# Edge sums from feature-major attributes, with edge masks and counts made on 98 partitions and fewer, larger zero fills

## The chip, the cores and the metric

The kernel runs on one core of one Trainium2 chip. The metric is the device time of one execution in microseconds. Before the change it was 1322.37 us, the median of three runs (1321.51 to 1324.39).

## The reference

Two layers of a graph network run over 50,000 nodes of 128 features and 25,000 edges; `dst` is sorted, and denser at low node numbers (50000 times the square of a uniform number).

```python
# layer 0
sums   = segment_sum(edge_attr, dst, num_nodes)
counts = segment_sum(ones, dst, num_nodes)
agg    = sums / maximum(counts, 1)[:, None]
h      = relu(concat([x, agg]) @ W1 + b1)            # 256 -> 256
x      = layernorm(x + h @ W2 + b2)
# layer 1
q, k, v = split(x @ qkv_w.T + qkv_b)                 # gathered: q[dst], k[src], v[src]
w      = softmax over the edges of one dst of (q*k per head of 16) / 4
attn   = segment_sum(v * w, dst)
x      = layernorm(x + attn @ out_w.T + out_b)
```

## The kernel before

The kernel is written by hand with semaphores; each engine runs its own list in the order of the code, and no scheduler changes it. Edges are padded to 25,088 and go in 49 groups (`EG`) of 512; nodes go in 98 groups (`NG`) of 512. There are four parts in time.

**Setup.** SP loads `dst` as 128 rows of 196 edges, twice, the second one shifted by an edge (`cur_r`, `prev_r`). DVE compares them: `same` is 1 where an edge has the node of the edge before. From it come `reset` for layer 1 and, by a running maximum, the place of each segment's first edge and so the count and its reciprocal. `same`, `reset` and the reciprocal counts are stored in DRAM (L275, L276, L279); `same` comes back as a row for each edge group (L285) and the reciprocal counts come back turned by 128 (L291). DVE also makes scatter and gather indices, and the table `needs_i` that tells POOL and SP how much must have been scattered, stored or zeroed before a step (L722). ACT issues 13 fills of 512 KB that zero the scratch table (L491).

**Edge loop**, 49 groups. SP loads 256 KB of attributes into one of four slots, 512 bytes to a descriptor (L268). PE turns them into feature-major form (L969) and spreads the mask row over 128 partitions (L972); ACT copies the mask to SBUF (L513); DVE runs a scan, `state = mask * state + attribute` (L742), whose last value starts the next group's. PE turns the sums back (L980); DVE scales two of the four tiles by the reciprocal counts (L748), ACT the other two (L519). POOL scatters the rows of the last edge of each segment into the DRAM table, four indirect DMAs a group (L410); indices of all other edges are out of bounds and are skipped. ACT issues three 512 KB fills in every four groups, each only when the one four groups before has landed.

**Node loop**, 98 groups. SP loads node rows and the summed rows (L370, L361); `mean_load` waits until enough groups are scattered and enough is zeroed. PE turns them (L999), ACT and DVE split them into high and low parts (L534 and others), PE multiplies, and normalised rows are stored in the table and in `out`. POOL gathers the `dst` rows of layer 1 as they become ready (L417).

**Attention loop**, 49 groups: gathers of `src` rows, PE projections, DVE scans for the softmax, a scatter into `out`.

The order around the change is set by the code: PE does not begin the node loop before all means are made (`a_mean`, `a_mean_act`), and ACT does not evacuate the first node group (L534) before its list of edge-loop work and fills is through.

Of the kernel before, what the change touches and what calls it, by code (L numbers as in the profile page):

```python
# [21 lines left out]
EROW = EPAD // P  # L36
# [7 lines left out]
ZROWS = -(-NODES // (EG * P))  # L44
ZSTEP = P * ZROWS
ZFILLS = 3
ZFIRST = EG - 1 - EG // 4 * ZFILLS
# [3 lines left out]
LATE = 1  # L51


def build(nc, x, attr, dst_tile, next_tile, src_tile, dst_row, prev_row, first_dst, last_dst, w1, b1, w2, b2, qkv_wT, qkv_b, out_wT,
# [3 lines left out]
    same_d = nc.dram_tensor("same_scratch", (EPAD,), BF16).ap()  # L58
    reset_d = nc.dram_tensor("reset_scratch", (EPAD,), BF16).ap()
    rcount_d = nc.dram_tensor("rcount_scratch", (EPAD,), F32).ap()  # L60
# [3 lines left out]
    with ctx:  # L64
# [24 lines left out]
        zeros = sb("zeros", [P, 4 * P])  # L89
# [6 lines left out]
        start_row = sb("start_row", [1, P + 1])  # L96
        start_in = sb("start_in", [P, 1])
        needs = sb("needs", [P, 3])
        needs_i = sb("needs_i", [1, 3 * P], I32)
        need_scattered = needs_i[:, 0:NG]  # L100
        need_stored = needs_i[:, P:P + EG]
        need_zeroed = needs_i[:, 2 * P:2 * P + EG]
# [7 lines left out]
        attr_sb = sb("attr_sb", [P, 4, TILES, P])  # L110
# [4 lines left out]
        attr_tail = sb("attr_tail", [P, TILES, P])  # L115
# [22 lines left out]
        def lend(tensor, n, cols, dt=F32, parts=P):  # L138

            flat = tensor[:, :, :, :].rearrange("p a b c -> p (a b c)")[0:parts, n * EROW:n * EROW + cols]  # L140
            return flat if dt == F32 else flat.bitcast(dt)


        cur_r, prev_r = lend(hT, 0, EROW, I32), lend(hT, 1, EROW, I32)
        cur_rf, prev_rf, same_r = (lend(hT, n, EROW) for n in (2, 3, 4))
        edge_no_i = lend(hT, 5, EROW, I32)
        edge_no, first_r, start_r, count_r = (lend(hT, n, EROW) for n in (6, 7, 8, 9))
        rcount_r = lend(x1, 0, EROW)
        dst_i, next_i = lend(x1, 1, EROW, I32), lend(x1, 2, EROW, I32)
        dst_f, next_f, inner_f, scatter_f = (lend(x1, n, EROW) for n in (3, 4, 5, 6))  # L150
        first_i, first_f, first_c = lend(x1, 7, EG, I32, NG), lend(x1, 8, EG, parts=NG), lend(x1, 9, EG, parts=NG)
        edge_end_i, edge_end = lend(o2, 0, 1, I32), lend(o2, 1, 1)
        last_i, last_f = lend(o2, 2, 1, I32, EG), lend(o2, 3, 1, parts=EG)
        base_i, base_f, base_c = lend(o2, 4, NG, I32, EG), lend(o2, 5, NG, parts=EG), lend(o2, 6, NG, parts=EG)
        zbase_i, zbase_f, zbase_c = lend(o2, 7, EG, I32, EG), lend(o2, 8, EG, parts=EG), lend(o2, 9, EG, parts=EG)
        same_bf = sb("same_bf", [P, EROW], BF16)
        reset_bf = sb("reset_bf", [P, EROW], BF16)
        rcount_l = xn[0:ET // 2, 0, 0:2, :]
        same_sb = an[:, 3, :, :].rearrange("p j f -> p (j f)").bitcast(BF16).rearrange("p (a e) -> p a e", e=GROUP)
# [4 lines left out]
        xs = attr_sb  # L164
# [8 lines left out]
        mx = sb("mx", [P, 4, GROUP + 1])  # L173
        rden = sb("rden", [P, TILES, HEADS])
        z3, o3 = xn, an
        xd = sb("xd", [P, 2, GROUP])
        same_row = xd[0:1, :, :].rearrange("p a e -> p (a e)").bitcast(BF16).rearrange("p (a e) -> p a e", e=GROUP)
# [8 lines left out]
        names = """weights_in ident_in bias_row_in zero_first rows_in tiles_in attr_tail_in zeroed bias_out bias_in masks_out rcount_out rcount_in  # L186
            consts_set zeros_set iota_done gate_sp gate_dve setup_v setup_t setup_c gate
            a_T a_same a_scan a_back a_mean a_mean_act
# [5 lines left out]
        zero_out = [sem(f"zero_out{k}") for k in range(ZFILLS)]  # L194
        dst_in = [sem(f"dst_in{k}") for k in range(4)]
        same_in = [sem(f"same_in{k}") for k in range(4)]
# [45 lines left out]
        def node_zeros(g, k):  # L242

            per = ZSTEP // GROUP
            assert ZSTEP % GROUP == 0 and 4 % per == 0
            return g // per + 1 if isinstance(g, int) else (g - k) // per + k // per + 1
# [876 lines left out]
```

## Time and profile before

| what | value |
|---|---|
| median of the runs | 1322.37 us |
| span of the profiled execution, first to last instruction | 1316.5 us |
| PE busy | 1081.6 us (82%) |
| DVE busy | 1081.2 us (82%) |
| ACT busy | 917.1 us (70%) |
| POOL busy | 818.0 us (62%) |
| first node transposes on PE | 140.16 us |
| DMA moved | 193.89 MB, mean 147 GB/s |

The profile gives no time of the profiled execution other than its span. The median lies 5.9 us above it, for what lies ahead of the first instruction and behind the last. Times on the trace are counted from the first instruction. Busy shares are means over the four parts, which have different limits; a part is read by its own windows.

### The profile page before, as it was taken

Reading aid. Unit: us, or ns where it says so; the run is one execution under the profiler, and the core shown is the slowest. Engines: PE = TensorE matmul, PEld = TensorE weight load, DVE = VectorE, ACT = ScalarE, POOL = GpSimd, SP = SyncE. Lnnn points to the kernel's source line nnn. Section 1 sums busy time; section 2 is a strip of 40 time slices with the busy share of each in tenths; the row PEclk is TensorE's granted clock in tenths of the full one; section 3 lists DMA queues with packets and bytes.
Section 4 is the critical chain, followed back from the end, with each engine's and each line's share of the span. In section 5 each row is a group of like instructions: output and inputs, shape, how many; then the busy total and the mean of one; then the engine's idle time right before and its main releaser. Section 6 shows DMA issues by size and latency. Waiting matters only on the chain. (4 is left out here: it accounts for less than half of the span.)

```text
span 1316.5 us, 26379 instructions
## 1 busy us (share of the span) xinstructions
PE 1081.6 (82%) x5888; PEld 788.1 (60%) x5888; DVE 1081.2 (82%) x3658; ACT 917.1 (70%) x2055; POOL 818.0 (62%) x792
## 2 busy tenths in 40 slices
PE   1787899999999999999999188877777777777762
PEld 0555688888888888888888145544444444444442
DVE  3888488998989898898989379999888878887882
ACT  0555478898988889898889455676646665666582
POOL 0677777777777741221212664777777777777776
PEclk9888899999999999999999598999989998999885
DMA  7999567767777776665655321112111212222111
GB/s 264 342 328 330 179 180 219 223 213 230 221 230 230 229 216 184 196 190 186 197 184 176 110 51 43 36 45 46 50 52 51 56 53 55 55 56 56 49 41 36
DMA packets 145073, 193.89 MB, mean 147 GB/s; under 512 B 36459, under 2 KB 70744, under 8 KB 145018
## 3 DMA queue, kind: packets, MB, share of 16 engines
q1 hardware_dynamic: 105998, 123.63, 30.7%
q0 software_dynamic: 25088, 43.70, 12.0%
q10 hardware_dynamic: 13932, 26.02, 5.6%
q14 instruction: 43, 0.35, 0.1%
q8 instruction: 12, 0.20, 0.1%
HBM read 97.82 MB, written 102.96 MB: 153 GB/s over the span
## 5 line engine op out<-in xcount | busy, mean ns | idle before, releaser
L417 POOL DMA_INDIRECT rows<-table_scratch,gather_i x196 | 197.2, 1006 | 250.2 <-SPq L386 192.6
L417 POOL DMA_INDIRECT attr_sb<-table_scratch,src_idx x196 | 209.3, 1068 | 78.7 <-issue 74.7
L410 POOL DMA_INDIRECT out<-an,out_idx x196 | 216.3, 1104 | 64.7 <-issue 61.3
L410 POOL DMA_INDIRECT table_scratch<-rows,scatter_i x196 | 194.4, 992 | 97.1 <-issue 50.6
L1024 PE MATMUL bank<-w_sb,hT 128*128 128x128 f32 x1568 | 201.1, 281 | 0.0
L1024 PEld LDWEIGHTS bank<-w_sb,hT 128*128 128x128 f32 x1568 | 182.4, 191 | 22.2 <-issue 22.2
L550 ACT ACTIVATE o<-o,nb,rs 128x128 f32<-128x128 f32 x392 | 160.8, 487 | 0.0
L601 ACT ACTIVATE xT<-bank 128x512 f32<-128x512 f32 x49 | 29.3, 597 | 164.5 <-PE bank L1046 164.5
L565 ACT ACTIVATE hT<-bank,b_sb 128x512 f32<-128x512 f32 x196 | 122.4, 676 | 5.4 <-PE bank L1013 5.4
L557 ACT ACTIVATE x<-x,nb,rs 128x128 f32<-128x128 f32 x294 | 123.0, 486 | 2.6 <-DVE nb L779 2.6
L534 ACT ACTIVATE x_hi<-bank 128x512 fp32r<-128x512 f32 x98 | 58.6, 598 | 69.0 <-PE bank L999 69.0
L1043 PE MATMUL bank<-ident,attr_sb 128*128 128x128 f32 x196 | 32.9, 293 | 84.0 <-DMA attr_sb<-table_scratch,src_idx 84.0
L1043 PEld LDWEIGHTS bank<-ident,attr_sb 128*128 128x128 f32 x196 | 23.0, 146 | 119.8 <-DMA attr_sb<-table_scratch,src_idx 91.6
L1013 PE MATMUL bank<-x_hi,w_hi 128*128 128x512 f32 x196 | 85.1, 434 | 0.0
L794 DVE BATCH_NORM_STATS2 st<-x 128x6 f32<-128x128 f32 x392 | 84.7, 278 | 0.0
L813 DVE BATCH_NORM_STATS2 st<-o 128x6 f32<-128x128 f32 x392 | 82.2, 272 | 0.3
L593 ACT ACTIVATE an<-xn,nb,rs 128x128 f32<-128x128 f32 x196 | 80.2, 489 | 0.4 <-DVE nb L873 0.4
L894 DVE TENSOR_TENSOR xn<-bank,rows 128x512 f32<-128x512 f32 x49 | 33.9, 691 | 55.5 <-PE bank L1073 55.5
L1013 PE MATMUL bank<-a_hi,w_hi 128*128 128x512 f32 x196 | 77.1, 393 | 0.0
L1013 PE MATMUL bank<-x_hi,w_lo 128*128 128x512 f32 x196 | 76.9, 392 | 0.0
L742 DVE TENSOR_TENSOR_SCAN sumT<-an,sumT,bank 128x512 f32<-128x512 bf16 x48 | 61.3, 1277 | 18.5 <-ACT an L513 16.9
L776 DVE TENSOR_TENSOR x_lo<-bank,x_hi 128x512 fp32r<-128x512 f32 x98 | 67.6, 690 | 10.8 <-ACT x_hi L534 10.7
(157 smaller groups left out, 2868.2 us busy)
## 6 DMA issues: line engine op xcount, KB each, us to landing
table_scratch<-zeros ACTq DMA_DIRECT2D x49, 512.0 KB, 6.8
an<-table_scratch SPq DMA_DIRECT2D x98, 256.0 KB
xn<-x SPq DMA_DIRECT2D x98, 256.0 KB
table_scratch<-x SPq DMA_DIRECT2D x98, 256.0 KB
out<-o SPq DMA_DIRECT2D x98, 256.0 KB
attr_sb<-attr SPq DMA_DIRECT2D x48, 256.0 KB
reset_sb<-reset_scratch SPq DMA_DIRECT2D x49, 128.0 KB, 3.0
table_scratch<-rows,scatter_i POOLq DMA_INDIRECT x196
```

Of the source, the lines that this page charges most:

```text
L410: pool.indirect_dma_start(out=target, out_offset=bass.IndirectOffsetOnAxis(ap=index[:, j:j + 1], axis=0), in_=source(j), in_offset=None, b ...
L417: pool.indirect_dma_start(out=target(j), out_offset=None, in_=source, in_offset=bass.IndirectOffsetOnAxis(ap=index[:, j:j + 1], axis=0), b ...
L550: i = nc.scalar.activation(o2[:, m, j, :], o2[:, m, j, :], ACT.Identity, bias=nb2[:, m, j:j + 1], scale=rs2[:, m, j:j + 1])
L557: i = nc.scalar.activation(x1[:, m, j, :], x1[:, m, j, :], ACT.Identity, bias=nb1[:, m, j:j + 1], scale=rs1[:, m, j:j + 1])
L565: i = nc.scalar.activation(hT[:, m % 2, c, :], banks[2 + 2 * (m % 2) + c][:, :], ACT.Relu, bias=b1_sb[:, c:c + 1])
L593: i = nc.scalar.activation(o3[:, m, j, :], z3[:, m, j, :], ACT.Identity, bias=nb3[:, m, j:j + 1], scale=rs3[:, m, j:j + 1])
L742: V.tensor_tensor_scan(sumT[:, k, :], same_sb[:, k % 2, :], banks[k % 2][:, :], start, ALU.mult, ALU.add).then_inc(s["a_scan"], 1)
L776: V.tensor_tensor(x_lo[:, k % 2, :], banks[0][:, :], x_hi[:, k % 2, :], ALU.subtract)
L794: i = V.bn_stats(st1[:, kz % 2, j, :], x1[:, kz, j, :])
L813: i = V.bn_stats(st2[:, kr % 2, j, :], o2[:, kr, j, :])
L1013: i = T.matmul(bank[:, :], left, right[:, m % 2, :], start=(n == 0), stop=(n == 5))
L1024: i = T.matmul(bank[:, j * P:(j + 1) * P], hT[:, m % 2, c, j * P:(j + 1) * P], w2_sb[:, c, :], start=False, stop=(c == 1 and j == TILES - 1))
```

## The change

1. `dst` comes as 98 rows of 256 edges. The mask is no longer sent through DRAM: its 98 x 256 bf16 values stay in SBUF, and PE picks a row with a one-hot column of the identity (`pick_bf`), which also spreads it over 128 partitions: two matmuls of 256 columns a group. The scan reads the mask from PSUM; ACT's copy of it is gone.
2. The attributes come from the host turned by group, so that a load puts a feature on each partition with 2 KB runs, and the scan reads them from SBUF. PE's turning of them is gone, and so is the separate tail tile.
3. PE turns counts on chip, and DVE takes the reciprocal from PSUM. The first four scans stand between steps of the setup.
4. ACT scales all four tiles of a group (DVE scales none), and masks and back-transposes run up to four groups apart.
5. A fill is 1 MB, with 8 KB to a partition. Four go ahead of the loop, one in every fourth group (twelve), nine behind the loop; ACT waits for none of them to land. `need_zeroed` counts by three regions of the table, and POOL loads two registers a group where it loaded one.
6. The bias splitting goes from DVE to POOL; the first four node loads of `x` move into the edge loop (groups 20 to 23), the first four `mean_load` stand together behind it, and layer 1's first four index and reset loads move into the node loop.

```diff
+EROW = 2 * P
+ER = EPAD // EROW                     # 98
+ZROWS = 16
 ZSTEP = P * ZROWS
+ZNUM = -(-NODES // ZSTEP)             # 25
+ZREGIONS = (0, 2, 10, ZNUM)
+ZFIRST = 4
+ZPACE = 4
...
             def attr_load(g, k):
-                wait(sp, s["a_T"], g - 3)
+                wait(sp, s["a_scan"], g - 3)
-                sp.dma_start(attr_sb[:, k, :, :],
-                             attr[bass.ds(g * GROUP, GROUP), :].rearrange("(j p) f -> p j f", p=P))\
+                sp.dma_start(attr_sb[:, k, :], attrT[bass.ds(g, 1), :, :].rearrange("g p e -> (g p) e"))\
...
-                sp.wait_ge(s["zeroed"], node_zeros(g, k))
+                        if last_fill(node_base(g) + GROUP) > ZREGIONS[r]:
+                            sp.wait_ge(zero_out[r], region_zeroed(r))
...
-                    pool.wait_ge(s["zeroed"], pool.value_load(need_zeroed[:, g:g + 1], min_val=1, max_val=EG))
+                    pool.wait_ge(zero_out[0], region_zeroed(0))
+                    fills = [pool.value_load(need_zeroed[r - 1][:, g:g + 1], min_val=1, max_val=region_zeroed(r))
+                             for r in (1, 2)]
...
+            for z in range(ZFIRST):
+                zero_fill(z)
+            act.wait_ge(s["setup_v"], RCOUNT_MADE)
...
-                    for j in range(TILES // 2, TILES):
+                    for j in range(TILES):
...
+            for g in range(1, EG + 1):
+                mean_act(g, g % 4, g // 4)
+                if g % ZPACE == 0 and filled < ZNUM:
+                    zero_fill(filled)
+                    filled += 1
+            for z in range(filled, ZNUM):
+                zero_fill(z)
...
+            def sums(g, k, _=None):
+                dve.wait_ge(s["a_same"], g + 1)
+                dve.wait_ge(attr_in[k], slot_count(g, k, 16))
+                wait(dve, s["a_back"], g - 3)
+                wait(dve, s["a_scan"], g)
+                V.tensor_tensor_scan(sumT[:, k, :], banks[MASK_BANKS[k]][:, :], attr_sb[:, k, :], start,
+                                     ALU.mult, ALU.add).then_inc(s["a_scan"], 1)
...
+            def mask(g, k):
+                wait(pe, s["a_scan"], g - 3)
+                for half in range(2):
+                    i = T.matmul(banks[MASK_BANKS[k]][:, half * EROW:(half + 1) * EROW],
+                                 pick_bf[0:ER, bass.ds(g * 2 + half, 1)].to_broadcast((ER, P)), same_bf,
+                                 start=True, stop=True)
+                i.then_inc(s["a_same"], 1)
```

PE's list in the early groups of the edge loop before; banks 0 and 1 hold turned attributes, 4 and 5 the mask row, 2, 3, 6 and 7 the sums turned back.

```order
16 L969 MATMUL bank0<-ident,attr_sb 128x128 [waits a_scan,attr_in2]
17 L969 MATMUL bank0<-ident,attr_sb 128x128 x3
18 L972 MATMUL bank4<-xd,ones3 128x512 [waits same_in2]
19 L980 MATMUL bank3<-ident,sumT 128x128 [waits a_scan]
20 L980 MATMUL bank3<-ident,sumT 128x128
21 L980 MATMUL bank7<-ident,sumT 128x128 x2
```

The same place after; `hT` lends its memory to the mask rows and `o2` to the one-hot columns.

```order
17 L941 MATMUL bank3<-ident,sumT 128x128 x3
18 L910 MATMUL bank1<-hT,o2 128x256 [waits a_scan]
19 L910 MATMUL bank1<-hT,o2 128x256
20 L941 MATMUL bank2<-ident,sumT 128x128 [waits a_mean,a_scan]
21 L941 MATMUL bank2<-ident,sumT 128x128 x3
22 L910 MATMUL bank4<-hT,o2 128x256 [waits a_scan]
```

Four transposes a group are gone, and PE waits for no load in this loop.

ACT's list at the end of the edge loop before; L513 is the mask copy, L519 a mean, L534 the first evacuation of the node loop.

```order
99 L513 ACTIVATE an<-bank4 128x512
100 L519 ACTIVATE rows<-bank7,rcount_t 128x128 x2
101 L519 ACTIVATE rows<-bank6,rcount_t 128x128 x2
102 L534 ACTIVATE x_hi<-bank0 128x512
103 L535 ACTIVATE a_hi<-bank1 128x512
```

The same place after; L500 is a mean, L484 a fill of 1 MB from the zeros that `mx` lends, L487 the last one.

```order
68 L500 ACTIVATE rows<-bank3,rcount_t 128x128 x4
69 L484 DMA table_scratch<-mx 128x2048
70 L500 ACTIVATE rows<-bank2,rcount_t 128x128 x4
71 L484 DMA table_scratch<-mx 128x2048 x8
72 L487 DMA table_scratch<-mx 848x1x128
73 L518 ACTIVATE x_hi<-bank0 128x512
```

Nine DMA issues now stand between ACT's last mean and its first node evacuation.

## Rows read from the trace of the kernel before

**Rows 1.** The page's 40 slices: PE's busy tenths, granted clock, DMA share.
```profile
PE   1787899999999999999999188877777777777762
PEclk9888899999999999999999598999989998999885
DMA  7999567767777776665655321112111212222111
```

**Rows 2.** Windows: length, PE, PEld, DVE, ACT, POOL busy, PEclk, DMA share, GB/s.
```profile
50.00:130.00 80.00, 63.72 (x333) 43.73 (x331) 64.40 (x110) 44.33 (x112) 60.79 (x64) 0.83 1.02 328
300.00:500.00 200.00, 200.00 (x1256) 166.74 (x1256) 180.89 (x849) 179.05 (x441) 141.90 (x141) 1.00 0.73 225
```

**Rows 3.** DMA queues in 50:130: packets, MB, share of 16 engines.
```profile
q10 hardware_dynamic: 7433, 14.33, 52.0%
q1 hardware_dynamic: 19767, 9.80, 41.5%
q0 software_dynamic: 2027, 2.11, 8.3%
```

**Rows 4.** The scan by its line; waits of 36:136; PE's attribute transposes in 36:136.
```profile
L742 DVE TENSOR_TENSOR_SCAN sumT<-an,sumT,bank x48: 1269/1280/1281, 34.6 to 135.3; 128x512 f32<-128x512 bf16 x48
...
DVE sumT L742 <- ACT an L513: 16.9, 27, 1.3
...
L969 PE MATMUL bank<-ident,attr_sb 128*128 128x128 f32 x183 | 34.0, 318 | 0.0
```

**Rows 5.** Timeline of the setup: start, length, engine, line, what.
```profile
3.82 0.26 DVE L681 CAST hT<-hT 128x196 f32<-128x196 int32 x1 [1.59 <-DMA hT<-prev_row]
...
16.24 0.55 DVE L722 TENSOR_SCALAR needs_i<-bank 1x384 int32<-1x384 f32 x1 [0.96 <-PE bank L953]
...
33.25 1.22 DVE L742 TENSOR_TENSOR_SCAN sumT<-an,bank 128x512 f32<-128x512 bf16 x1 [13.58 <-ACT an L513]
34.58 1.28 DVE L742 TENSOR_TENSOR_SCAN sumT<-an,sumT,bank 128x512 f32<-128x512 bf16 x1
```

**Rows 6.** Timelines of ACT and PE in the edge loop, clock high and low.
```profile
39.73 0.62 ACT L519 ACTIVATE rows<-bank,rcount_t 128x128 f32<-128x128 f32 x2
...
102.69 0.65 PE L980 MATMUL bank<-ident,sumT 128*128 128x128 f32 x4 [0.64 <-DVE sumT L742]
...
114.49 0.60 PE L972 MATMUL bank<-xd,ones 1*128 1x512 bf16 x1
115.03 1.11 PE L980 MATMUL bank<-ident,sumT 128*128 128x128 f32 x4
```

**Rows 7.** Timeline from the edge loop's last means, and PE's last node products.
```profile
137.33 0.62 ACT L519 ACTIVATE rows<-bank,rcount_t 128x128 f32<-128x128 f32 x2 [1.29 <-PE bank L980]
...
140.16 1.09 PE L999 MATMUL bank<-ident,xn 128*128 128x128 f32 x4 [2.87 <-DMA xn<-x]
...
142.14 0.60 ACT L534 ACTIVATE x_hi<-bank 128x512 fp32r<-128x512 f32 x1 [4.19 <-PE bank L999]
...
722.14 2.05 PE L1024 MATMUL bank<-w_sb,hT 128*128 128x128 f32 x16
```

**Rows 8.** Fills: setup timeline of ACT's queue and SP's, then landings and later issues.
```profile
18.52 12.72 ACTq L491 DMA_DIRECT2D table_scratch<-zeros  x10
...
24.09 1.62 SPq L313 DMA_DIRECT2D b_sb<-b  x1
...
DMA to landing us min/median/max: 3.9/6.8/10.1
...
L491 ACTq DMA_DIRECT2D table_scratch<-zeros x35: 541/549/655, 35.7 to 131.9; - x35
```

**Rows 9.** POOL's scatters, gathers and register loads by line.
```profile
L410 POOL DMA_INDIRECT table_scratch<-rows,scatter_i x196: 967/972/1378, 39.2 to 292.0; - x196
L417 POOL DMA_INDIRECT rows<-table_scratch,gather_i x196: 991/997/1252, 295.7 to 745.6; - x196
...
L433 POOLq TENSOR_LOAD <-needs_i x49: 283/301/1523, 36.5 to 278.7; - x49
```

More of the change, by code:

```diff
@@ L146, in build @@
[L146 to L152, printed above, removed]
+        cur_r, prev_r = lend(hT, 0, EROW, I32, ER), lend(hT, 1, EROW, I32, ER)
@@ L344, in layer1_loads @@
                         .then_inc(out_idx_in[m], 16)
-            for g in range(4):
-                layer1_loads(g, g)
             sp.wait_ge(s["needs_made"], 1)
@@ new lines, in _ @@
+            sums(2, 2)
+            dve.wait_ge(s["setup_t"], 4)
+            then(V.reciprocal(rcount_t[:, :].rearrange("p (b c) -> p c b", c=2),
+                              banks[7][:, 0:2 * P].rearrange("p (c b) -> p c b", c=2)[:, :, 0:ER]))
+            assert done[0] == RCOUNT_MADE
+            dve.wait_ge(s["tiles_in"], 48)
+            then(V.tensor_tensor(inner_f, dst_i, next_i, ALU.is_equal))
+            then(V.scalar_tensor_tensor(scatter_i[:, :], inner_f, SKIP, dst_i, ALU.mult, ALU.add))
@@ L710, in _ @@
+            then(V.tensor_scalar(gather_i[:, :], dst_i, float(NODES - 1), None, ALU.min))
+            assert done[0] == TILES_MADE
+            then(V.tensor_scalar(reset_bf, same_bf, 2.0 * FAR, -FAR, ALU.mult, ALU.add))
+            assert done[0] == RESET_MADE
             dve.wait_ge(s["needs_in"], 32)
@@ L753, in _ @@
-            steps(dve, EG, 1, sums)
+            for r in (1, 2):
+                then(V.tensor_scalar(needs[0:EG, 1 + r:2 + r], last_f, float(ZREGIONS[r] * ZSTEP),
+                                     float(region_zeroed(r)), ALU.is_ge, ALU.mult))
+            assert done[0] == NEEDS_FOUND
+            sums(3, 3)
+            dve.wait_ge(s["setup_t"], 5)
+            V.tensor_scalar(needs_i[:, :], banks[6][0:1, 0:4 * P], 1.0, None, ALU.max).then_inc(s["needs_made"], 1)
+            steps(dve, EG, 0, sums, begin=4)
@@ L959, in _ @@
-            pe.wait_ge(s["attr_tail_in"], 32)
-            def edge_sums(g, k, _=None):
-                if inside(g, EG):
-                    last = isinstance(g, int) and g == EG - 1
-                    if not last:
-                        pe.wait_ge(attr_in[k], slot_count(g, k, 16))
-                    wait(pe, s["a_scan"], g - 1)
-                    for j in range(TILES):
-                        src = attr_tail[:, j, :] if last else attr_sb[:, k, j, :]
-                        T.transpose(banks[k % 2][:, j * P:(j + 1) * P], src, ident[:, :])
-                    pe.wait_ge(same_in[k], slot_count(g, k, 16))
-                    T.matmul(banks[4 + k % 2][:, :], ones3[0:1, :], same_row[:, k, :], start=True, stop=True)\
-                        .then_inc(s["a_T"], 1)
-                h, m = g - 1, (k - 1) % 4
+            pe.wait_ge(s["setup_v"], 7)
```

319 lines of the change are left out of this document (136 added, 183 removed).

## The prediction

> **What bounds the kernel now.** I read the page's slices first [rows 1]: after one thin slice PE runs at eight or nine tenths, then at nine through slice 22 (the node loop), then at seven or eight. The DMA engines stand at nine tenths only in slices 2 to 4, the edge loop. So the parts must be read apart.
>
> The node loop is PE's: 200.00 us busy in 200, at a granted clock of 1.00, which is 2.4 GHz, with the DMA at a share of 0.73 [rows 2]. It runs from PE's first node transposes at 140.16 to 724.2 [rows 7], 584.0 us for 98 groups, 5.96 each. The change gives PE nothing less to do here, and nothing in the attention loop behind it. What can move the end is when the node loop begins to flow, which is ACT's first `x_hi` at 142.14 [rows 7]. I take every microsecond of that as a microsecond of the whole, because PE has no slack behind it to win one back or to hide one.
>
> The stretch ahead has two pieces. The setup keeps DVE from its first scan until 33.25 [rows 5]; nearly all of the end of it is ACT issuing fills. Then 48 scans start from 34.6 to 135.3 [rows 4]: 100.7 / 47 = 2.14 us a group, though a scan takes 1.28. The windows name the limit: the DMA share is 1.02 in 50:130 [rows 2]. The queues give its parts [rows 3]: fills 52.0%, attributes 41.5%, scatters 8.3%, that is 1.11, 0.89 and 0.18 us of a 2.14 us group. It isn't a pure DMA limit: PE never waits for an attribute load (idle 0.0 at L969) and DVE waits 16.9 us for ACT's mask copy [rows 4]. Both limits lie together, near 2.1.
>
> **The change, part by part.**
>
> *Setup.* DVE's work from the first comparison to `needs_i` takes 3.82 to 16.8, 13.0 us [rows 5]. The new chain loses about nine copies and small steps of some 0.27 us (2.4 us; that's the 0.26 of the cast in rows 5), and gains four scans at 1.33 (the distance of 33.25 and 34.58 in rows 5), 5.3 us. The first scan waits for the identity, a POOL cast and the mask, which I put at 7 us, some 2 us of standing in DVE's chain; operands of 256 columns for 196 and the split of counts cost another 1 to 2. Together 3.8 + 13.0 - 2.4 + 5.3 + 2 + 1.5 = 23 us for the start of group 4, with four groups done. Bounds: 20 if nothing stands, 27 if the four first attribute loads, beside 4 MB of fills, land late. The DRAM trips are gone, and with them ACT's 12.72 us of fill issues ahead of the loop [rows 8]; only four fills are left there. The weights and attribute loads 4 to 7 are issued by then. In the bad stretch of before an SP issue took up to 1.62 us [rows 8]; twelve such would be 19 us from about 9 us on, 28: it's the same upper bound again, since four groups are in SBUF already.
>
> *A group of the loop*, four floors:
> - DVE: 1.33, the scan alone; its two means a group go to ACT. That the mask comes from PSUM and the attributes from SBUF is one PSUM operand as before, so I cost it at nothing.
> - ACT: two means take 0.62 [rows 6], so a pitch near 0.26 and four in 1.14; with a quarter of a 0.549 us issue [rows 8] and a wait, 1.4.
> - PE: four transposes and the mask, 0.65 + 0.4 at the high clock, 1.11 + 0.60 = 1.71 at the low one (1.2 GHz) [rows 6]. The mean grant was 0.83 [rows 2]. PE has less to do now, and could spend more time low.
> - DMA: 52.0% of 80 us on 16 engines over 7433 packets is 89.5 ns for a 2 KB packet [rows 3]. 256 KB are then 128 x 89.5 / 16 = 0.72 us. Attributes in 2 KB runs: 0.72 instead of 0.89. Fill, 256 KB a group instead of 384: 0.72 instead of 1.11, if 8 KB runs move at the rate of 2 KB ones. 1.43 us of work over the share of 1.018 - 0.083 that scatters leave is 1.53.
>
> The longest is 1.53, with PE at the low clock above it and a bursty 1 MB fill that no floor has in it. I take 1.65. Bounds: 1.42 (all floors but ACT's hidden, 8 KB runs faster) and 1.95 (PE low throughout and loads late). 45 groups give 74 us. Four `x` loads in the loop are 4 x 0.72 / 0.935 = 3 us. The last scan ends at 23 + 74 + 3 = 100; before it was 136.6.
>
> *Between the loops.* The last sums turn back (0.7) and four means follow (1.2): 102. PE can turn node group 0 at once, since its rows were loaded in the loop; the 2.87 us wait for `xn` [rows 7] is gone. But nine fill issues stand ahead of `x_hi` on ACT. At 0.549 each [rows 8] that is 5.0 us: 107, and I add 1 for a full DMA: 108. Against 142.1 this is 34 us less.
>
> *Behind it.* The 8.8 MB of late fills need 8.8 MB / 0.328 = 27 us at the loop's rate [rows 2], until about 135; the first node groups have their four slots loaded, and later loads are issued three groups, 18 us, ahead. Node loads wait for all fills only from group 17 on, some 100 us later. POOL's scatters of edge groups 31 and up wait for them too; at 4 x 1.30 = 5.2 us a group [rows 9] POOL comes to group 31 near 27 + 161 = 188. Nothing is late there. The second register load a group takes 0.3 us [rows 9] beside a POOL that stands on DMA instructions; uncovered it would cost 49 x 0.3 = 15 us of POOL's time. The gathers begin at 295.7, and 196 at 1.30 would end at 551; the last starts at 745.6 [rows 9], so POOL stands for some 190 us in the node loop, and again it costs nothing. Bias splitting on POOL is over before its first scatter.
>
> *Scatter against node loop.* This is the slack that shrinks. The node loop moves up by 34 us, the first scatter only from 39.2 to about 27. Node group 3 needs rows below 2048, 11 edge groups; with one more for the count, 39.2 + 12 x 5.2 = 101.6 before, for transposes near 155. That was 53 us of slack, and is now about 31.
>
> The sum is 1316.5 - 34 = 1282.5 of span. With the 5.9 us that the median lies above the span, 1288.
>
> **Rivals.**
>
> *The late fills hold ACT.* Ten fills took 12.72 us to issue in setup, 1.27 each where a free one takes 0.549, and one landed after 6.8 [rows 8]: 6.8 / 1.27 = 5.4 fills, some 2.8 MB, were in flight when the issuer was held. If that limit is of bytes, 6.0 MB of the last 8.8 must move before ACT is free, at 0.328 to 0.41 MB/us (1.27 us a fill) 15 to 18 us and not 5: about 12 more, 1300. If it's one of packets, 8 KB runs make eight packets an engine and fill, nine fills 72, under the 86 of 5.4 old fills of 16, and nothing is held. The trace can't tell these apart; 8 KB contiguous on both sides makes me take the second.
>
> *Attribute loads come late: slower than before.* The four slots are now freed by the scan itself. With a landing time L the pitch is (L + 0.38 + 1.28 + 0.1) / 4. From L = 7.9 us the pitch is 2.42 and the gain is gone. At the 10.1 us that the slowest fill took to land [rows 8] it is 2.97: 45 x 2.97 + 26 = 160 for the last scan, 60 us later than forecast, 1348. For it: 8 KB fill packets beside 2 KB load packets. Against it: the same four slots at 2.14 us left PE no idle time [rows 4], so L was under some 6.5 with more fills in flight; and a fill is there in only half the time.
> The Trainium skill ("DMA: Bandwidth & Descriptors", section on queues, rings and completion order) says that each engine takes turns between queues packet by packet, which would give a fill of 8 KB packets four times the bytes of a load while both run. No row before has 8 KB packets on a data queue. By that rule one load lands in each 3.4 us of fill, a stall of about a microsecond in every four groups, which is inside my 1.65 and not this rival.
>
> *Node loop waits for scatters.* If the loop ends at 85 and the scatter starts at 30, slack falls to some 13 us; it would need another 13 of POOL to bite, and would only return part of the gain: about 1285.
>
> *PE stays at the low clock*, 1.75 a group and a slower first node group: 1294. Part of the likeliest case's range.
>
> *The loop doesn't get shorter*: only if neither mask copy nor fill bytes held it. Then the earlier start alone is left (33 to 23 and four groups done, less the fills behind), near 1310.
>
> **How the numbers follow.** Forecast, 0.60: 1288, by its own terms 1275 (pitch 1.42, start 20) to 1302 (pitch 1.95). Fills hold ACT, 0.26: 1300. Loop not shorter, 0.05: 1310. Scatter waits, 0.03. Late loads, 0.06: a third of it ends within 0.2% of before, two thirds beyond. The range 1272 to 1311 leaves out the late loads and some of the sums of bad bounds. A measurement tells about 0.2% (2.6 us) from no change. Faster 0.93, same 0.03, slower 0.04.
>
> **What would show it.** The first node evacuation on ACT near 108; scans of 1.28 us at a pitch near 1.65 from about 23; the DMA share near 1.0 in the loop and fills at some 90 ns for each 2 KB; nine fill issues at about 0.55 us. Wrong would be: issues of over a microsecond behind the loop (first rival), DVE waiting on attribute loads for more than 1 us a group (second), PE idle in the first node groups with a wait of SP on scatters (third), or a node loop that no longer takes 584 us.

## The result, and the profile after

The changed kernel takes 1305.07 us, the median of four runs (1302.86 to 1306.23), beside 1322.65 us (1321.51 to 1324.39) for the kernel before on the same chip: a ratio of 0.987 [0.985, 0.989]. It is 17.6 us faster; 34 were forecast. Its profiled execution took 1305.95 us, 1.85 more than the span of 1304.1. Every run on record lies 1.8 to 1.9 us above its span. So of the 5.9 us that the forecast put between span and median some 4 must be that the profiled execution of before was faster than the median; the forecast of the gain doesn't use it.

The two spans differ by only 12.4 us. That lies in these two executions: from the start of PE's last node products to the end, where both kernels do the same, it is 1316.5 - 722.14 = 594.4 us before and 1304.1 - 704.68 = 599.4 after, and in the profiles of the experiments that stretch varies from 593.3 to 601.6 with no regard to the edit. So profiles are compared at the end of the node loop below, where the gain is 722.14 - 704.68 = 17.5.

The page's slices (PE's busy tenths, granted clock, DMA share):

```profile
PE   4675899999999999999996478888677777777762
PEclk8776899999999999999999698998998998989975
DMA  8999576677777766565654311111121112121111
```

Beside [rows 1], the node loop now begins in slice 4, and the DMA engines are full from the first slice on. Then the loop's DMA queues in 30:95 (packets, MB, share of 16 engines), the scan by its line, and DVE's wait in 20:130 (us, times, longest):

```profile
q1 hardware_dynamic: 5885, 10.72, 50.5%
q10 hardware_dynamic: 1296, 9.44, 37.7%
```

```profile
L661 DVE TENSOR_TENSOR_SCAN sumT<-bank,sumT,attr_sb x48: 1282/1283/1284, 10.1 to 100.5; 128x512 f32<-128x512 f32 x48
...
DVE sumT L661 <- DMA attr_sb<-attrT: 14.6, 13, 4.0
```

A fill packet now takes 37.7% of 65 us on 16 engines over 1296, 302 ns for 7.28 KB on average; a 2 KB attribute packet takes 89 ns. Per 1,000 bytes that is 41.5 ns, where the 2 KB fills of [rows 3] took 46.4, and the attribute loads take 49.0. Together they come out near the forecast's DMA floor. DVE's timeline at the start shows the first scan, the fourth, and the first of group 4:

```profile
8.58 1.22 DVE L661 TENSOR_TENSOR_SCAN sumT<-bank,attr_sb 128x512 f32<-128x512 f32 x1 [3.15 <-DMA attr_sb<-attrT]
...
18.21 1.28 DVE L661 TENSOR_TENSOR_SCAN sumT<-bank,sumT,attr_sb 128x512 f32<-128x512 f32 x1
...
24.46 2.70 DVE L661 TENSOR_TENSOR_SCAN sumT<-bank,sumT,attr_sb 128x512 f32<-128x512 f32 x2 [4.40 <-PE bank L941]
```

From 24.46 to 100.5 there are 44 steps of 1.73 us. Scans that wait for nothing follow each other at 1.4 us (two take 2.70), and the 14.6 us of waiting for attribute loads are the other 0.33 a step. Between the loops, ACT's timeline (ACTq is its DMA issues) is what differs from the forecast:

```profile
101.55 0.34 ACTq L484 DMA_DIRECT2D table_scratch<-mx  x1
...
102.97 0.34 ACTq L484 DMA_DIRECT2D table_scratch<-mx  x1
...
103.34 1.28 ACTq L484 DMA_DIRECT2D table_scratch<-mx  x1
103.47 0.62 ACT L500 ACTIVATE rows<-bank,rcount_t 128x128 f32<-128x128 f32 x2
104.66 8.17 ACTq L484 DMA_DIRECT2D table_scratch<-mx  x6
112.86 1.33 ACTq L487 DMA_DIRECT2D table_scratch<-mx  x1
114.23 0.60 ACT L518 ACTIVATE x_hi<-bank 128x512 fp32r<-128x512 f32 x1 [10.13 <-issue]
```

Two issues of a fill take 0.34 us, and then each takes about 1.3. `x_hi` of node group 0 comes at 114.23, 27.9 us before that of [rows 7]. At the end of the node loop only 17.5 are left. PE's transposes of node groups 0, 1, 4 and 12 and its last node products show where 10.4 us went:

```profile
104.15 1.12 PE L960 MATMUL bank<-ident,xn 128*128 128x128 f32 x4 [1.23 <-ACT rows L500]
...
116.30 1.09 PE L960 MATMUL bank<-ident,xn 128*128 128x128 f32 x4 [10.18 <-DVE a_lo L740]
...
139.18 1.11 PE L960 MATMUL bank<-ident,xn 128*128 128x128 f32 x4 [5.22 <-DMA xn<-x]
...
190.97 0.66 PE L960 MATMUL bank<-ident,xn 128*128 128x128 f32 x4 [1.85 <-DMA xn<-x]
...
704.68 2.05 PE L985 MATMUL bank<-w_sb,hT 128*128 128x128 f32 x16
```

Two loads of `x` are late. SP's timeline has them, with what it issued just ahead of the second:

```profile
128.84 0.33 SPq L276 DMA_DIRECT2D xn<-x  x1
...
181.59 0.60 SPq L303 DMA_DIRECT2D src_idx<-src_i  x1
182.29 0.63 SPq L306 DMA_DIRECT2D reset_sb<-reset_scratch  x1
...
186.61 0.53 SPq L306 DMA_DIRECT2D reset_sb<-reset_scratch  x1
187.26 0.36 SPq L276 DMA_DIRECT2D xn<-x  x1
```

The `x` load of group 4 isn't issued three groups ahead: its slot comes free when the rows of group 0, which has the same slot, have been read for the last time (`n_z`), 14.6 us behind `x_hi` of group 0. PE would want it at 134.0, so it has 5 us to land, and takes over 10. The kernel before gave it no more room: SP's issue and PE's transposes of group 4 there are

```profile
156.32 0.33 SPq L370 DMA_DIRECT2D xn<-x  x1
```

```profile
161.26 0.60 PE L999 MATMUL bank<-ident,xn 128*128 128x128 f32 x4
```

and no wait, at a DMA share of 0.54 in 156:161. What is new is what fills the DMA at that time. The windows of these microseconds (length; PE, PEld, DVE, ACT, POOL busy; clock, DMA share, GB/s) and the DMA queues of each:

```profile
104.00:130.00 26.00, 15.67 (x79) 13.24 (x80) 4.98 (x8) 6.83 (x13) 19.91 (x21) 0.68 1.01 392
...
128.00:134.00 6.00, 5.96 (x38) 4.76 (x36) 3.14 (x12) 2.35 (x4) 4.48 (x6) 1.00 0.89 199
134.00:140.00 6.00, 0.82 (x4) 0.83 (x5) 0.69 (x1) 0.00 (x0) 3.36 (x4) 0.80 0.92 239
```

```profile
q10 hardware_dynamic: 597, 1.05, 80.7%
...
q1 hardware_dynamic: 429, 0.80, 36.1%
q10 hardware_dynamic: 385, 0.19, 33.9%
```

In 128:134 the fill queue q10 has the engines, and SP's queue q1 has no row at all, though the load was issued at 128.84. In 134:140 both run; q10's 385 packets are of 512 bytes, from the last fill of 848 rows, at 0.339 x 96 us / 385 = 85 ns each. An attribute packet of that size took 27 ns before (41.5% of 1280 us over 19767, [rows 3]). The last fill has 864 such packets, 54 to an engine if all 16 share them, so I estimate 54 x 85 ns = 4.6 us of every engine for it. The queues don't share 134:140 evenly. In 134:136 they have

```profile
q10 hardware_dynamic: 278, 0.14, 70.2%
...
q1 hardware_dynamic: 27, 0.05, 6.4%
```

and in 136:138 q10 has 101 packets and q1 139: the load gets through as the small packets run out. SP itself was held too: its issues at 130.53 and 134.76 took 3.01 and 2.27 us, where 0.33 is usual.

The Trainium skill ("DMA: Bandwidth & Descriptors", section "Queues, rings and completion order") has each engine alternate between queues by packet, and means by a packet a run of descriptors, about 9 to 17 and at most 64. The profile counts every contiguous piece as a packet (a 1 MB fill is 128 of 8 KB), so by that rule an engine may finish its 54 small pieces of the last fill before it turns to the load. The counts above are in accord with that. They don't prove it: the trace doesn't name the engine of a packet, and POOL's queue q0 has 95 packets in 128:134, so other queues had some turns.

### The profile page after: what moved, and what is told of

The parts are those of the page before. It is cut to its first block and busy times, and to the rows that moved or that the text cites. A ratio compares the mean times of both kernels' runs of the same rounds, so it can differ in the third digit from the quotient of the medians.

```text
span 1304.1 us, 25654 instructions
## 1 busy us (share of the span) xinstructions
PE 1062.2 (81%) x5742; PEld 777.4 (60%) x5742; DVE 1053.8 (81%) x3543; ACT 913.9 (70%) x2104; POOL 826.3 (63%) x797
## 5 line engine op out<-in xcount | busy, mean ns | idle before, releaser
L383 POOL DMA_INDIRECT out<-an,out_idx x196 | 221.1, 1128 | 65.3 <-issue 62.2
L534 ACT ACTIVATE o<-o,nb,rs 128x128 f32<-128x128 f32 x392 | 160.8, 487 | 0.0
L1004 PE MATMUL bank<-ident,attr_sb 128*128 128x128 f32 x196 | 34.1, 301 | 81.7 <-DMA attr_sb<-table_scratch,src_idx 81.7
L661 DVE TENSOR_TENSOR_SCAN sumT<-bank,sumT,attr_sb 128x512 f32<-128x512 f32 x48 | 61.6, 1283 | 24.1 <-DMA attr_sb<-attrT 14.6
```

The costliest lines, as they stand in the source:

```text
L383: pool.indirect_dma_start(out=target, out_offset=bass.IndirectOffsetOnAxis(ap=index[:, j:j + 1], axis=0), in_=source(j), in_offset=None, b ...
L534: i = nc.scalar.activation(o2[:, m, j, :], o2[:, m, j, :], ACT.Identity, bias=nb2[:, m, j:j + 1], scale=rs2[:, m, j:j + 1])
L661: V.tensor_tensor_scan(sumT[:, k, :], banks[MASK_BANKS[k]][:, :], attr_sb[:, k, :], start, ALU.mult, ALU.add).then_inc(s["a_scan"], 1)
```

## The experiments

Ratios are to the kernel before, run on the same chip. "x_hi" is ACT's first node evacuation (114.2 in the changed kernel), "end" the start of PE's last node products or group of them (704.7).

**Late fills one at a time in the node loop.**

```diff
-            for z in range(filled, ZNUM):
-                zero_fill(z)
...
+            late = (0, 0, 1, 1, 2, 5, 7, 9, 11)
+
+            def node_act_fills(g, k, _=None):
+                node_act(g, k)
+                if isinstance(g, int):
+                    for n, at in enumerate(late):
+                        if at == g:
+                            zero_fill(filled + n)
```

> The changed kernel with its nine late fills moved off the place behind ACT's last mean: two each behind the first evacuations of node groups 0 and 1, one behind group 2, one each behind groups 5, 7, 9 and 11; bytes and everything else as in the changed kernel. Theory A (the late fills cost the missing time twice, first by holding ACT for 10.1 us at 104.1, then because node group 4's rows, issued at 128.84, land 10 us later, behind fill packets): ACT's first x_hi stands at 105 to 106 and not at 114.2, node group 4 waits 0 to 2 us and not 5.2, and the end of the node loop comes 13 to 17 us earlier, 1305.1 to about 1290. Rival B (the bytes alone count: 9 MB must pass before node group 4 can be loaded, whoever issues them): x_hi comes earlier, but the first node groups then wait for loads by the same amount, and the time stays within 3 us of 1305. Rival C (node group 4 is late because its slot comes free late, not because of fills): the 5.2 us wait stays whatever the fills do, and the gain is 9, 1296.

1293.85 us, 0.980 [0.977, 0.983]. x_hi 108.7, end 695.8. PE's timeline at node group 4, and ACT's two issues behind node group 0:

```profile
129.96 0.66 PE L967 MATMUL bank<-ident,xn 128*128 128x128 f32 x4 [1.63 <-DMA xn<-x]
...
108.73 0.82 ACTq L484 DMA_DIRECT2D table_scratch<-mx  x2
```

The issues take 0.41 us each, and group 4 waits 1.63 instead of 5.22. Of the 8.9 us gained, 5.5 lie ahead of x_hi, though the last scan started 2.5 us later in this execution (103.0), and 3.4 in the node loop. That is less than the 13 to 17 expected, but neither rival fits, since both terms fell. So the block of nine was the fault in both places.

**The same, from node group 5 on**: `late = (5, 6, 7, 8, 9, 10, 11, 12, 13)`.

> As the run before, but the nine fills stand one each behind node groups 5 to 13, none in the first five groups. Theory A: x_hi at 105, node group 4 waits nothing (its load lands in 4 to 5 us, in an empty DMA); each later fill of 8 KB packets beside a load with some 5 us of room costs 0 to 1.5 us a group, so 1286 to 1297. Rival B: the same bytes beside the node loop's own loads must be paid somewhere, nine groups of a 3 us stall, 1305 or more. Rival C: the group 4 wait of 5.2 us stays. A further risk of this form: POOL's scatters of edge groups 31 and up and the node loads from group 17 wait for the last fill, issued near 185 us; if that bites, POOL stands near 183 us and PE near group 17, some 5 to 10 us back.

1298.15 us, 0.983 [0.979, 0.986]; x_hi 109.9, end 703.3. Group 4 waits for nothing. But group 12 waits 7.14, where the fills now meet the eight loads for layer 1 that the change moved there, and the time is just above theory A's range. The block of fills is what makes group 4 wait; a cost reappears where fills meet other loads.

**Layer 1's first loads one group at a time.**

```diff
-                if isinstance(g, int) and g == 12:
-                    for q in range(4):
-                        layer1_loads(q, q)
+                if isinstance(g, int) and 11 <= g < 15:
+                    layer1_loads(g - 11, g - 11)
```

> The changed kernel with one edit: the four pairs of index and reset loads of the attention loop, issued together by SP ahead of the x load of node group 12 (181.6 to 187.1 in the trace), stand one pair each behind the summed-row loads of node steps 11 to 14. Theory A (the burst of eight issues makes the x load of group 12 5.7 us late and PE stands 1.85 us): that wait goes, PE's pitch of groups 11 to 12 falls from 7.9 to 5.9 us, the time falls by 2 us, to 1303. Rival (the wait there is from the scatters' or fills' DMA traffic, not from the order on SP): the pitch stays at 7.9 or the stall moves to a group beside it, 1305.

1302.66 us, 0.985 [0.982, 0.988], which overlaps the changed kernel. Its trace is clearer: the wait of group 12 is gone, that of group 4 stays at 5.60, and the end is 702.2, 2.5 us earlier (the wait of group 12 had cost 2.0).

**All fills in the loop**: `ZPACE = 2`.

> The changed kernel with a fill in every second group of the edge loop instead of every fourth: 21 fills are issued in the loop and none behind it. Theory A with a DMA-bound loop: 512 KB of fill and 256 KB of attributes a group are 2.15 us of DMA work, over 0.93 some 2.3 us a group against 1.7 now, so the last scan ends near 122 to 128 and not at 101.8, x_hi follows within 3 us, node group 4 waits nothing, and the sum is 1305 + 22 - 10 - 8 = about 1309. If bytes were free in the loop (an engine sets its pitch): last scan near 105, time 1288 to 1290. If the loop becomes worse than its bytes (attribute loads starve behind 8 KB packets): last scan beyond 135, time over 1317.

1312.11 us, 0.994 [0.992, 0.996]; last scan begins at 123.0, x_hi 128.7. Group 4 doesn't wait, but the loop pays for the bytes. In 30:95 the fill queue now has

```profile
q10 hardware_dynamic: 2088, 15.22, 58.8%
```

where it had 37.7%. Fills behind the loop are worth having (7 us by the medians); it's their bunching that costs.

**Both spreads together**: `late = (0, 0, 1, 2, 4, 5, 7, 8, 10)` and the loads at 11 to 14.

> Both edits that helped, with a finer choice of places: the nine late fills behind node groups 0 (two), 1, 2, 4, 5, 7, 8 and 10, and the attention loop's first index and reset loads one pair each at node steps 11 to 14. In the run with fills at 0, 0, 1, 1, 2, 5, 7, 9, 11 node group 4 still waited 1.63 us, behind five fills in 12 us, and groups 11 to 13 lost 0.6, 2.2 and 2.0 us where the last fill met the burst of eight issues. Theory A: with four fills before group 4 its wait falls under 1 us, and the loss at groups 11 to 13 goes, so 1294 - 4 to 5 = 1289 to 1290. Rival (any 9 MB in the first eleven node groups cost some 4 us, wherever they stand): 1293 to 1294.

1293.59 us, 0.979 [0.976, 0.981]; end 695.3. Group 4 waits for nothing, but group 12 (the expectation of `e9` calls it 13) waits 3.33 us, beside the last fill: in 168:180 its 864 packets took 34.1% of the engines for 0.43 MB. The time is the rival's.

**Run length of the late fills**, 2 KB in `e6`, 4 KB in `e10` (for fills 16 and up, not the last).

```diff
-                if base + ZSTEP <= NODES:
+                if z >= 16 and base + ZSTEP <= NODES:
+                    act.dma_start(table_d[base:base + ZSTEP, :].rearrange("(p a b) f -> p a (b f)", p=P, b=4),
+                                  zeros[:, 0:4 * P].unsqueeze(1).to_broadcast((P, ZROWS // 4, 4 * P)))\
```

> The changed kernel with one edit: the nine late fills are made of 2 KB runs (512 of them in a fill, where there were 128 of 8 KB); bytes, places and order stay. If the hold of ACT (nine issues, 1.3 us each once some stand in the queue, 10.1 us until x_hi) is a limit of packets in flight, the issues behind the third take 2.7 us each, the pace at which 1 MB drains, and x_hi comes at some 125, 10 us later; time about 1312. If it is a limit of bytes in flight or a fixed cost of an issue made right behind another, issues stay at 1.3 us and x_hi at 114. On node group 4: if 8 KB packets crowd out its 2 KB load packets in turns, the wait of 5.2 us shrinks to 2 or less with 2 KB fill packets (time 1302); if only the bytes ahead of it count, it stays at about 5 us (time 1305).

> The changed kernel, with the late fills still in a row, but those from number 16 on in 4 KB runs, where they were 8 KB. With 8 KB runs a late fill's issue took 1.28 to 1.36 us, with 2 KB runs 2.74. Theory A, ACT is held by the number of packets that are still out: twice the packets bring the limit within the nine fills, the first issues take about 1.3 and the later ones 2.7, x_hi of the first node group comes at 117 to 122, time 1305 to 1309. Theory B, the price is that of writing the descriptors beside a full DMA, in proportion to their number: 1.3 x 2 = 2.6 for each issue, x_hi near 124. Theory C, 1.3 us is a fixed price of an issue beside a full DMA, and 2 KB runs are slow for another reason, the drain: all issues 1.3, x_hi at 114 as in the changed kernel, 1305.

1308.97 us (0.990 [0.988, 0.992]) and 1309.26 us (0.990 [0.986, 0.993]); x_hi 125.2 and 118.4. ACT's timelines, with 2 KB and with 4 KB:

```profile
105.18 16.46 ACTq L484 DMA_DIRECT2D table_scratch<-mx  x6
121.67 3.49 ACTq L491 DMA_DIRECT2D table_scratch<-mx  x1
```

```profile
105.45 10.06 ACTq L484 DMA_DIRECT2D table_scratch<-mx  x6
115.54 2.79 ACTq L491 DMA_DIRECT2D table_scratch<-mx  x1
```

The sixes are not alike inside. With 2 KB the first two take 1.35 and 1.45 us and the other four 3.0 to 3.8, one in each 3.41 us from 108.04 to 121.67, which is 307 GB/s: fills go out as fast as the DMA drains them. Its q10 has in 108:121 (4.02 MB in 13 us, 309 GB/s)

```profile
q10 hardware_dynamic: 2026, 4.02, 88.2%
```

With 4 KB five take 1.4 to 1.6, the sixth 2.29 and the last fill 2.79; with 8 KB all from the third in the row on take 1.3 to 1.5. The hold comes sooner the more packets a fill has, which is what theory A of `e10` expected (117 to 122), and 2.6 us for every issue is refuted. The price ahead of the hold is nearly the same in the three forms, 1.3 to 1.7 us, though 1 MB is 512, 256 or 128 packets; in `e1_fills_spread` two in a row took 0.82 together, so it shows only in a longer row. What makes it up stays open. With ACT held for longer, node group 4's load was issued 4.2 and 11 us later than in the changed kernel, with less of the backlog left, and its wait was 1.77 us with 4 KB and nothing with 2 KB, with the last fill in its old form. Neither number of `e6`'s expectation for that wait is tested by this.

**Attribute loads back in 512-byte runs** (the host's layout turned by tile of 128 edges).

> The changed kernel with one edit: the attribute loads come in 512-byte runs, four to a partition (the host lays each 128-edge block out by feature), as long as before the change, and still feature-major. It prices the run length alone. Theory (the loop's pitch of 1.73 us, from 24.5 to 100.5 for 44 steps, is mostly set by DMA): 256 KB take 512 x 27 / 16 = 0.87 us of the 16 engines and not 0.72, so the pitch grows by 0.15 to 0.17 us, the last scan comes 7 us later, and the time rises by about 7 us, to 1312. Rival (PE at its low clock or the scan's own turn sets the pitch, DMA has room): last scan within 2 us, time 1305 to 1307.

1310.63 us, 0.991 [0.989, 0.993]; last scan 106.3, x_hi 119.9. The queue of the loads in 30:95 has

```profile
q1 hardware_dynamic: 19087, 10.23, 53.9%
```

and DVE waits 22.9 us for them in 20:130. The longer runs are worth 5.8 us at the last scan.

**DVE makes two of the four means again**, with banks and waits to match.

> The changed kernel with one part undone: DVE makes the means of two of the four tiles again, three groups behind the scan, and ACT the other two; the back-transposes use four banks as before the change. DVE then needs 1.28 + 0.43 us a group; the closest two scans of before stand 1.70 us apart. Theory A (the gain in pitch, 2.14 to 1.73 us, comes from bytes and from the mask's shorter way, and DVE's means were not what held it): floors of 1.70 on DVE and about 1.6 on DMA meet, the pitch goes from 1.73 to 1.8 or 1.9, last scan at 104 to 108, time 1308 to 1312. Rival (DVE's share was half the gain): pitch 2.0 or more, last scan beyond 112, time over 1315.

1313.69 us, 0.993 [0.990, 0.996]; last scan 105.0, x_hi 120.1. Its window in the loop, ahead of the changed kernel's:

```profile
50.00:95.00 45.00, 37.07 (x148) 24.77 (x149) 42.09 (x73) 15.20 (x49) 34.33 (x36) 0.50 0.96 330
```

```profile
50.00:95.00 45.00, 30.10 (x144) 20.69 (x144) 31.13 (x25) 27.13 (x98) 34.33 (x36) 0.66 0.95 332
```

DVE is busy 42.09 of 45 us instead of 31.13, and PE's clock is granted at 0.50, its low level (1.2 GHz), for all of it. Most of its scans stand 1.7 us apart, which is its own work (1.28 + 0.43). Means on ACT are worth 4.6 us at the last scan. In both runs the end comes some 8.8 us later than in the changed kernel; the other 3 are in the node loop, where group 12 waits 3.1 and 2.9 us.

**The form of the last fill.** `e9` (with both spreads of `e5_best`) and `e12` (in the changed kernel) make it 106 packets of 4 KB from 106 partitions. `e11` keeps the old form, and has the last late fill behind node group 8 and layer 1's loads in steps 12 to 15, apart in time; `e13` is `e11` with the 106 packets.

```diff
-                    act.dma_start(table_d[base:NODES, :].rearrange("(p r) f -> p r f", p=ZTAIL),
-                                  zeros[0:ZTAIL, 0:P].unsqueeze(1).to_broadcast((ZTAIL, (NODES - base) // ZTAIL, P)))\
+                    act.dma_start(table_d[base:NODES, :].rearrange("(p r) f -> p (r f)", p=106),
+                                  zeros[0:106, 0:8 * P])\
```

> The kernel of e5_best (late fills one by one behind node groups 0, 0, 1, 2, 4, 5, 7, 8 and 10; layer 1's first loads one group at a time) with one change: the fill of the last 848 rows goes as 106 packets of 4 KB from 106 partitions, where it was 864 packets of 512 bytes from 16. e5_best waited 3.33 us for the x load of node group 13 and then had a slow group (9.4 and 8.7 us for two groups of 5.9). If the shape of the tail fill caused it, the wait of group 13 falls under 1 us, its distance to about 6, and the time to 1288, 5 us under e5_best's 1293.6. Rival: it is any fill that meets layer 1's loads there; then the wait stays near 3 us and the time near 1293. Both expect x_hi of the first node group near 107.

> Both measures of e5_best, but kept apart in time: the nine late fills go behind node groups 0, 0, 1, 1, 2, 4, 5, 6 and 8, so that the last one (848 rows, again 864 packets of 512 bytes) is issued near 156, and layer 1's first index and reset loads go one group at a time in SP's steps 12 to 15, from about 172 on. In e5_best and e9_tail106 the two met near 167, and the x load of node group 13 or 12 came 3.3 and 5.5 us late. If their meeting is the cause, no wait for an x load between node groups 10 and 16 is over 1 us, and the time is about 1288, 5 us under e5_best. Rival: layer 1's loads alone do it (each reset row is read 128 times), or something else that happens near 170 to 180, such as POOL's scatters that wait for the last fill; then a wait of 2 to 5 us stays and the time is 1293 or more. A smaller risk: two fills each behind groups 0 and 1 give node group 4 its wait of 1.6 us back, as in e1_fills_spread.

> The changed kernel with one edit: the last late fill (848 rows) goes as 106 packets of 4 KB from 106 partitions, where it was 864 packets of 512 bytes from 16. In the changed kernel the x load of node group 4 was issued at 128.84 and PE had its rows at 139.18, 5.22 us late; in 128 to 134 the fill queue moved 597 packets and SP's queue none at all, in 134 to 140 the fill queue moved 385 packets of 512 bytes, 33.9% of the engines' time, beside the load. Theory A, the small packets of the tail fill are what the load stands behind: the wait of node group 4 falls under 1.5 us, the slow group after it goes too, and the time is about 1298 to 1300. Theory B, it is the backlog of the 8 KB fills: the wait stays between 4 and 6 us and the time near 1305. x_hi of the first node group stays at 114 under both.

> The kernel of e11_apart (late fills behind node groups 0, 0, 1, 1, 2, 4, 5, 6 and 8; layer 1's first loads in SP's steps 12 to 15) with the last fill as 106 packets of 4 KB. e11_apart waited 1.66, 2.06 and 3.36 us for the x loads of node groups 4, 7 and 9, the last right behind the issue of the tail fill at 157.9. Theory A (small packets): the wait of 3.36 us goes under 1, and with it the slow group behind it, so 1285 to 1287. Theory B: any fill costs it, wait near 2 or more, time 1289 to 1291. It is also the candidate for the fastest version.

`e9` 1297.49 us (0.981 [0.979, 0.984]), `e11` 1290.64 (0.978 [0.974, 0.981]), `e12` 1305.98 (0.987 [0.984, 0.989]), `e13` 1295.32 (0.978 [0.976, 0.981]). The longest waits of the first three, for groups 12, 10 and 4:

```profile
180.24 1.12 PE L966 MATMUL bank<-ident,xn 128*128 128x128 f32 x4 [5.53 <-DMA xn<-x]
```

```profile
169.43 0.63 PE L966 MATMUL bank<-ident,xn 128*128 128x128 f32 x4 [3.36 <-DMA xn<-x]
```

```profile
138.95 1.12 PE L960 MATMUL bank<-ident,xn 128*128 128x128 f32 x4 [4.10 <-DMA xn<-x]
```

and 4.95 at 167.2 (group 10) in `e13`. Taken plainly, that refutes theory A each time. The intervals of `e11` and `e13` overlap. But the 106 packets were a faulty test. In `e12` the queues of 134:140 have

```profile
q10 hardware_dynamic: 41, 0.16, 8.6%
```

which is 1.4 engines of 16: the fill sat on one or two engines for some 15 us, and each of those also carries its part of the loads. The Trainium skill states why ("DMA: Bandwidth & Descriptors", section "Why a DMA increments its semaphore by 16 and not by 1"): a DMA uses the largest number of engines up to 16 that divides its slowest dimension, and for 106 that is two. The trace agrees. In `e11` layer 1's loads, alone from 179.5 on, made no group wait, so the last fill remained the suspect, and a fair form was needed: 128 packets of 3,392 bytes.

```diff
+                    act.dma_start(table_d[base:NODES, :].rearrange("r f -> (r f)").rearrange("(p c) -> p c", p=P),
+                                  zeros[:, 0:NODES - base])\
```

> The changed kernel with the last late fill (848 rows) as 128 packets of 3,392 bytes from 128 partitions. The 106 packets of e12_after_tail106 weren't a fair test: they took 8.6% of the 16 engines in 134 to 140, so about 1.4 engines worked on them at a time, for over 12 us, and those engines carry a part of each load too. The trace of the changed kernel has its 864 packets of 512 bytes at about 85 ns each, beside node group 4's load. Theory A, the form of the last fill is what node group 4's load stands behind: its wait falls from 5.2 to under 2.5 us, time 1299 to 1302. Theory B, the backlog of the eight 8 KB fills is: the wait stays at 4 or more, time near 1305.

> e11_apart with the last late fill as 128 packets of 3,392 bytes from 128 partitions, spread over all engines as the 1 MB fills are. e11_apart waited 3.36 us for a node load behind its 512-byte form, e13_apart_tail106 4.95 us behind 106 packets of 4 KB on one or two engines. Theory A: the last fill now costs no more than any other in the node loop, the wait near node group 10 is under 1 us and its slow group goes, 1285 to 1288. Theory B, any fill at that place costs a node load 3 us: wait 2 to 5 us, 1290 to 1295.

`e14` 1305.78 us (0.988 [0.986, 0.989]), `e15` 1289.19 (0.975 [0.973, 0.978]). In `e14` PE's wait at node group 4, and the queues of 128:134 (q10, q1) and of 134:140 (q1, q10):

```profile
137.82 0.66 PE L960 MATMUL bank<-ident,xn 128*128 128x128 f32 x4 [1.69 <-DMA xn<-x]
```

```profile
q10 hardware_dynamic: 296, 1.51, 71.9%
q1 hardware_dynamic: 71, 0.13, 8.4%
...
q1 hardware_dynamic: 400, 0.74, 38.5%
q10 hardware_dynamic: 7, 0.01, 0.8%
```

The wait falls from 5.22 to 1.69, and SP's issues take 0.33 us again. Here the load was issued 0.8 us further behind the last fill (16.7 for 16.0), so at least 2.8 of the 3.5 us are the form of the last fill: half to two thirds of the wait, and the rest are the fills before it. The slow group behind the wait is gone too (6.0 us for 8.4). The time is no shorter than the changed kernel's, against the 1299 to 1302 expected: x_hi was 1.4 us later in that execution, group 2 came 0.8 later behind group 1, group 12 waited 3.2 instead of 1.85 and had a slow group behind it, some 2.9 in all, and the end is 703.9 beside 704.7. So theory A holds for the wait, and its price in the whole isn't shown by this run. In `e15`, PE's waits in 104:210:

```profile
PE bank L966 <- DVE a_lo L746: 2.1, 1, 2.1
PE bank L966 <- DMA xn<-x: 1.7, 1, 1.7
```

Here the node loop runs free behind group 4. x_hi is at 107.9 and the end at 690.8, 13.9 us ahead of the changed kernel. It has the lowest median measured, 2.5% under the kernel before, between the times of its two theories; its interval overlaps that of `e11`.

## Why the prediction was wrong

The sign was right, and the gain was half of the forecast. Its steps in order, in profiled executions:

- *Setup*: 23 forecast for group 4, 24.46 measured. Right within its bounds, 1.5 late.
- *A group of the loop*: 1.65 and 3 us for the `x` loads forecast, together 1.71 a group, 1.73 measured, and a last scan that ends at 101.8 for 100. DVE's own turn is 1.4, not 1.33, and its waits for loads are 13 of about 1.1 us each, nothing like the second rival. The DMA floor was the right one: `e7_attr512` and `e4_pace2` move bytes or packets and the loop follows. The 8 KB runs moved at the rate of 2 KB ones, as taken, or a tenth faster. ACT's four means were the right trade, by `e8_means_split`.
- *Between the loops*, "nine fill issues stand ahead of `x_hi` ... at 0.549 each": mis-sized. From the end of the last mean's work at 104.1 to 114.2 it is 10.1 us where 5 + 1 stood, and the means ended 2.1 later than forecast. x_hi is 6.2 us late. The first rival named the mechanism, an issuer that is held, but not its size (12 more): a hold by packets is real (`e6_late_2k`, `e10_late_4k`), and it isn't what 8 KB fills meet. Its reading of [rows 8] as a hold isn't settled: the 1.27 of a setup fill is also what fills in a row take here with no such hold.
- **The step that failed is *Behind it***: "the first node groups have their four slots loaded, and later loads are issued three groups, 18 us, ahead. ... Nothing is late there." The order of the code gives three groups, the slot doesn't: it comes free with `n_z` of group 0, which left 5 us, and 4 to 5 us is what loads get all along the node loop, in both kernels. The backlog of fills reaches to about 138 (135 was forecast), and the two were never laid side by side. Group 4's transposes come 11.3 us behind group 3's instead of 5.9 (5.4, with the wait of 5.22), and PE then runs at its low clock until 144.3 (0.50 in 139.2:144.3), which makes that group 8.4 us, 2.5 more. The eight loads moved to step 12, for which the forecast had no term, cost 2.0 (7.9 us for 5.9, with the wait of 1.85). With 0.5 in groups 1 to 3 that is the 10.4. `e1_fills_spread` takes the block of fills away and both terms shrink; `e3_layer1_spread` removes the second alone; `e14_after_flat` shows that the last fill's small packets were over half of the 5.22.
- *Scatter against node loop*: no wait of the node loop for scatters showed. Right.
- *Turns between queues*: the prediction counted a turn as one packet of the profile, and the forecast had no price for a load that stands behind a fill for longer. The rows of 134:136 (278 packets against 27) don't bear that count out.

The sum: 34.1 forecast, less 6.2, less 10.4, is 17.5. The medians say 17.6. With both faults mended (`e15_apart_flat`) the gain at the end of the node loop is 31.3 us by the traces, and 33.3 by the medians: most of the rest of the forecast was there to be had.

## What to carry to other kernels

Work that is moved behind a loop lands on the start of the next one: lay its DMA backlog beside the first load there that isn't already in its slot, and take that load's issue time from what frees the slot, not from the distance in the code. Issue bulk stores one at a time between other work; in a block they held ACT here for 1.3 us each from the third on, and their bytes stood ahead of the next load. Look at the last, odd piece of a split transfer as closely as at the rest: its packets and the number of engines it spreads over.

## What was not expected of the hardware

- A 1 MB fill took 0.34 us to issue alone and about 1.3 from the third in a row on; why stays open. In 2 KB runs it took 1.35 to 1.67 at first and 3.0 to 3.8 once held, the pace at which the DMA drained (309 GB/s).
- Stores of 512 bytes from 16 partitions took 76 ns (`e5_best`, 168:180) to 85 ns each (changed kernel, 134:140) beside node loads, where loads of 512 bytes took 27 in [rows 3].
- After a wait of 5.22 us PE was slow until 144.3, 2.5 us more: four transposes take 1.11 us at 139.18. At 190.97, after a wait of 1.85, they take 0.66.
- A load issued beside a backlog of another engine's fills moved no packet for about 5 us (q1 in 128:134), with the DMA share at 0.89 and only 199 GB/s moved, and SP's next two issues took 3.01 and 2.27 us. With the last fill in 128 packets (`e14_after_flat`) q1 has 71 packets in 128:134, and those issues took 0.33.
